# Transposed one-hots made once beside the second run and loaded in the attention layers, with the table store one batch earlier

### Which function is being tuned?

```python
x = _layernorm(x + rgcn(x))            # 8 relations, segment_sum over dst
x = _layernorm(x + sage(x))            # segment_sum over dst, L2 norm, batch norm, relu
x = _layernorm(x + gat(x))             # three of:
    feat = (h @ W).reshape(N, 4, 64)
    el, er = sum(feat * al), sum(feat * ar)
    e = leaky_relu(el[src] + er[dst], 0.2)
    ex = exp(e - segment_max(e, dst)[dst])
    a = ex / maximum(segment_sum(ex, dst)[dst], 1e-9)
    h = relu(segment_sum(a[:, :, None] * feat[src], dst) (+ h))
x = _layernorm(x + gcn(x))             # segment_sum(h[src] * norm, dst)
```

### What was edited?

Each piece of transposed one-hots (17 steps) is compared once, block by block, beside the second run, and stored to DRAM; in the attention layers SyncE loads a batch's 16 into one of two buffers, and VectorE's and GpSimd's comparisons there are gone. SyncE's wait ahead of a batch's loads is on `er_done` and no longer on `hott_ready`. The store of a finished block is asked for four batches behind, not five. ScalarE lowers the addresses of four steps together.

```diff
+HOTT = -(-S // NB)
+    hott_dram = nc.dram_tensor("hott_dram", (P, NB * HOTT * P), BF, kind="Internal").ap()
...
                 for i in range(NB):
                     after.act(act, i)
                     burst(done_by(i))
+                    after.act_end(act, i)
...
+        def load_piece(self, act, i):
+            act.dma_start(self.piece[:], dloc_dram[i * HOTT:(i + 1) * HOTT, :].rearrange("s e -> (s e)")
+                          .partition_broadcast(P)).then_inc(self.piece_in, 16)
...
+        def act_end(self, act, i):
+            act.wait_ge(self.piece_made, i + 1)
+            act.dma_start(hott_dram[:, i * HOTT * P:(i + 1) * HOTT * P], self.piece[:]).then_inc(self.piece_out, 16)
+            act.wait_ge(self.piece_out, 16 * (i + 1))
+            if i + 1 < NB:
+                self.load_piece(act, i + 1)
...
+            elif at == 9:
+                dve.wait_ge(self.piece_in, 16 * (i + 1))
+                nc.vector.tensor_tensor(self.piece[:], self.piece[:], ps[7][:, P:P + 1].to_broadcast([P, HOTT * P]),
+                                        ALU.is_equal).then_inc(self.piece_made, 1)
...
-    ASKED_BEHIND, KEPT_BEHIND, BEHIND = 1, 3, 5
+    ASKED_BEHIND, KEPT_BEHIND, BEHIND = 1, 3, 4
...
-        hot_t = sb(f"hott_{name}", [P, UG * P], BF, c)
-        dst_t = sb(f"dstt_{name}", [P, UG * P], BF, c)
+        hot_t = sb(f"hott_{name}", [P, 2, UG * P], BF, c)
...
-                k = KG - 1
-                pool.wait_ge(flags[k % GV], k // GV * 80 + 80)
-                pool.wait_ge(er_done, k)
-                nc.gpsimd.tensor_scalar(hot_t[:], dst_t[:], iota_p[:], None, ALU.is_equal).then_inc(last_hott, 1)
...
-                    if k:
-                        sp.wait_ge(hott_ready, k)
+                    if k >= 2:
+                        sp.wait_ge(er_done, k - 1)
+                    sp.dma_start(hot_t[:, k % 2, :], hott_dram[:, k * UG * P:(k + 1) * UG * P]).then_inc(hott_in[k % 2], 16)
                     if i:
                         sp.wait_ge(scans_done, k - (GV - 1))
-                    sp.dma_start(dst_t[:], dloc_dram[k * UG:(k + 1) * UG, :].rearrange("s e -> (s e)")
-                                 .partition_broadcast(P)).then_inc(flags[v], 16)
...
-                def edge_hots(k):
-                    dve.wait_ge(flags[k % GV], k // GV * 80 + 80)
-                    if k:
-                        dve.wait_ge(er_done, k)
-                    nc.vector.tensor_tensor(hot_t[:], dst_t[:], lane.to_broadcast([P, UG * P]),
-                                            ALU.is_equal).then_inc(hott_ready, 1)
...
-                    if n and n + 1 < KG - 1:
-                        edge_hots(n + 1)
...
                         if s % 4 == 0:
-                            steps = rows_of(act, regs, range(k * UG + s, k * UG + s + 4))
+                            steps = [[step_heads(a)[:, h, 0:DH] for h in range(H)]
+                                     for a in rows_of(act, regs, range(k * UG + s, k * UG + s + 4))]
+                            for j, parts in enumerate(steps):
+                                for a in parts if s + j in by_act(k) else ():
+                                    act.lower_ap(a)
...
                     if q == 0:
-                        if k == KG - 1:
-                            pe.wait_ge(last_hott, 1)
-                        else:
-                            pe.wait_ge(hott_ready, k + 1)
+                        pe.wait_ge(hott_in[k % 2], 16 * (k // 2 + 1))
```

More of the change, by code:

```diff
@@ L801, in _ @@
             def _(dve):
+                nc.vector.tensor_copy(ps[7][:, P:P + 1], iota_p[:])
                 nc.vector.tensor_copy(count, iota_f[:]).then_inc(counted, 1)
@@ L1007, in act @@
                 self.act_x(act, i + 1)
+        def act_end(self, act, i):
+            pass
         def act_last(self, act):
@@ L1101, in __init__ @@
             self.middle = sb("middle", [P, D], FP, c)
+            self.piece = sb("hott_piece", [P, HOTT * P], BF, c)
+            self.piece_in, self.piece_made, self.piece_out = (sem(f"{q}_a1") for q in ("piece_in", "piece_made", "piece_out"))
             self.less = sb("less_valid", [P, NBA], FP, c)
@@ L1113, in __init__ @@
                 "summed", "sq", "sq_summed", "less_made"))
+        def load_piece(self, act, i):
+            act.dma_start(self.piece[:], dloc_dram[i * HOTT:(i + 1) * HOTT, :].rearrange("s e -> (s e)")
+                          .partition_broadcast(P)).then_inc(self.piece_in, 16)
         def act_first(self, act):
+            self.load_piece(act, 0)
             act.wait_ge(self.degrees, 2)
@@ L1801, in aggregate_gat @@
         hot = sb(f"hot_{name}", [P, UG, P], FP, c)
-        hot_t = sb(f"hott_{name}", [P, UG * P], BF, c)
-        dst_t = sb(f"dstt_{name}", [P, UG * P], BF, c)
+        hot_t = sb(f"hott_{name}", [P, 2, UG * P], BF, c)
+        er3 = sb(f"er3_{name}", [P, NBA, H, 3], BF, c)
         marks = sb(f"marks_{name}", [UG * H, GV, 2, P], BF, c)
@@ L1822, in aggregate_gat @@
         tables_in = sem(f"tables_in_{name}")
-        names = ("step", "added", "hot", "hott", "filled", "framed", "window", "window_read", "elt", "ends", "rowsin", "copied", "carried", "flat", "init",
+        names = ("step", "added", "hot", "filled", "framed", "window", "window_read", "elt", "ends", "rowsin", "copied", "carried", "flat", "init",
                  "initread", "fwdtwo", "scans", "topt", "er", "erread", "zsummed", "zleaky", "zless", "zr", "ex",
                  "weightsin", "am", "fac", "facread", "rescaled", "scaled", "counted", "borders", "rest")
-        (step_done, added, hot_ready, hott_ready, el_filled, el_framed, window_done, window_read, elt_done, ends_ready, rows_in, ends_copied, carried, flat_ready,
+        (step_done, added, hot_ready, el_filled, el_framed, window_done, window_read, elt_done, ends_ready, rows_in, ends_copied, carried, flat_ready,
          init_ready, init_read, fwd2_done, scans_done, topt_done, er_done, er_read, z_summed, z_leaky, z_less, z_ready,
@@ L1829, in aggregate_gat @@
          rest) = (sem(f"{q}_{name}") for q in names)
-        scaled_by_pool, scaled_by_dve, hot_by_pool, last_hott = (sem(f"{q}_{name}") for q in (
-            "scaled_by_pool", "scaled_by_dve", "hot_by_pool", "last_hott"))
+        scaled_by_pool, scaled_by_dve, hot_by_pool = (sem(f"{q}_{name}") for q in (
+            "scaled_by_pool", "scaled_by_dve", "hot_by_pool"))
+        hott_in = [sem(f"hott_in_{name}{u}") for u in range(2)]
         flags = [sem(f"flags_{name}{v}") for v in range(GV)]
@@ L1841, in aggregate_gat @@
         R4 = UG * H
-        count, lane = ps[7][:, 0:P], ps[7][:, P:P + 1]
+        count = ps[7][:, 0:P]
         turned = ps[4]
@@ L1962, in _ @@
                 nc.vector.tensor_copy(part(0), er_all[:]).then_inc(er_parts, 1)
-                nc.vector.tensor_copy(lane, iota_p[:])
                 nc.vector.tensor_copy(count, iota_f[:]).then_inc(counted, 1)
@@ L2066, in within_rows @@
                     v = k % GV
-                    dve.wait_ge(flags[v], k // GV * 80 + 80)
+                    dve.wait_ge(flags[v], k // GV * 64 + 64)
                     dve.wait_ge(elt_done, k + 1)
@@ L2155, in accs @@
                     return ahead(dve, regs, k * 4 + q, sums_of)
-                edge_hots(0)
                 dve.wait_ge(tables_in, 32)
@@ L2166, in _ @@
                 edge_sums(0)
-                edge_hots(1)
                 logits(0)
@@ L2252, in _ @@
                             for h in range(H):
-                                ins = nc.scalar.mul(step_heads(weighed[:, s, :])[:, h, 0:DH], step_heads(steps[s % 4])[:, h, 0:DH],
+                                ins = nc.scalar.mul(step_heads(weighed[:, s, :])[:, h, 0:DH], steps[s % 4][h],
                                                     ex[:, k % GV, s, h:h + 1])
@@ L2268, in el_of_edges @@
                 def el_of_edges(k):
-                    pe.wait_ge(flags[k % GV], k // GV * 80 + 80)
+                    pe.wait_ge(flags[k % GV], k // GV * 64 + 64)
                     pe.wait_ge(window_read, k + 1)
@@ L2300, in er_of_edges @@
                     for s in range(q * 4, q * 4 + 4):
-                        ins = nc.tensor.matmul(er_bank[:, s * 3 * H:(s + 1) * 3 * H], hot_t[:, s * P:(s + 1) * P],
+                        ins = nc.tensor.matmul(er_bank[:, s * 3 * H:(s + 1) * 3 * H], hot_t[:, k % 2, s * P:(s + 1) * P],
                                                er_rows[s % 4], start=True, stop=True)
@@ L2507, in build @@
     er_all = right("er_all", [P, NBA, H], FP, ctx)
-    er3 = right("er3", [P, NBA, H, 3], BF, ctx)
     w_g0, gam, bet = right("wg0", [P, 2, D + 2 * H], FP, c_g0), right("gam", [P, D], FP, c_g0), right("bet", [P, D], FP, c_g0)
```

### What does the profiler show before the change?

The page is one execution under the profiler, slowest core; times in us unless marked ns, Lnnn a source line. Parts: engine busy times, 40 slices in busy tenths (PEclk is TensorE's granted clock), DMA queues, the critical chain, the costliest instruction groups (busy, mean ns, idle before and its releaser), DMA issues. The chain is left out here.

```text
span 7001.0 us, 129668 instructions
## 1 busy us (share of the span) xinstructions
PE 5141.7 (73%) x17468; PEld 3026.2 (43%) x17468; DVE 4655.9 (67%) x12475; ACT 2635.3 (38%) x10329; POOL 4470.3 (64%) x4726
## 2 busy tenths in 40 slices
PE   9977777777777578777767777767776776667666
PEld 4444555444333344444434444434444444344333
DVE  5155565555555688888878888878676676655555
ACT  3310000000000366767646777747566565200000
POOL 0067777677777276767567777747565564577776
PEclk9988888777888777778767778867666667777777
DMA  6544444433333455555435555524444443344443
GB/s 202 155 132 123 123 123 122 115 109 109 109 109 109 128 142 144 149 146 145 122 106 140 141 146 141 146 74 138 118 125 119 113 125 100 115 117 116 116 116 107
DMA packets 491034, 881.28 MB, mean 126 GB/s; under 512 B 141017, under 2 KB 322546, under 8 KB 490073
## 3 DMA queue, kind: packets, MB, share of 16 engines
q0 software_dynamic: 220816, 608.37, 31.8%
q1 hardware_dynamic: 232144, 232.88, 10.9%
q10 hardware_dynamic: 37242, 31.74, 1.5%
HBM read 757.78 MB, written 114.77 MB: 125 GB/s over the span
## 5 line engine op out<-in xcount | busy, mean ns | idle before, releaser
L1879 POOL DMA_INDIRECT rows_a<-table,rows_tile x2310 | 2211.9, 958 | 1184.9 <-PE ps L2341 615.0
L915 PE MATMUL ps<-rows_a,hot_a 128*128 x4980 | 1873.7, 500 | 764.1 <-DMA rows_a<-table,rows_tile 370.3
L2341 PE MATMUL ps<-weighed_a,hot_a 128*128 128x260 f32 x4980 | 2055.6, 535 | 103.3 <-ACT weighed_a L2253 87.8
L2253 ACT ACTIVATE weighed_a<-rows_a,ex_a 128x64 f32 x8532 | 2071.8, 334 | 58.4 <-issue 39.1
L830 DVE TENSOR_TENSOR agg<-agg,ps 128x256 f32 (+1 forms) x2490 | 1044.4, 419 | 1178.6 <-PE ps L915 1106.5
L760 POOL DMA_INDIRECT rows_a<-table,rows_tile x1489 | 1410.5, 947 | 476.0 <-issue 270.8
L915 PEld LDWEIGHTS ps<-rows_a,hot_a 128*128 128x128 f32 x4980 | 1032.0, 238 | 1529.9 <-DVE agg L830 854.3
L2147 DVE TENSOR_TENSOR agg<-agg,ps 128x260 f32 x2490 | 1032.2, 415 | 315.5 <-PE ps L2341 194.9
L2341 PEld LDWEIGHTS ps<-weighed_a,hot_a 128*128 128x128 f32 x4980 | 1076.7, 250 | 309.9 <-issue 175.6
L760 POOL DMA_INDIRECT rows_a<-table,row x759 | 721.3, 950 | 231.8 <-issue 152.1
L814 DVE TENSOR_TENSOR hot_a<-ps,dloc 128x1024 f32<-128x1024 f32 x312 | 379.3, 1217 | 0.0
(11 more groups left out here) (365 smaller groups left out, 4527.5 us busy)
## 6 DMA issues: line engine op xcount, KB each, us to landing
rows_a<-table SPq DMA_DIRECT2D x6528, 1.0 KB
dstt_a<-dloc_dram SPq DMA_DIRECT2D x156, 512.0 KB
rows_a<-table SPq DMA_DIRECT2D x4608, 1.0 KB
rows_a<-table,rows_tile POOLq DMA_INDIRECT x3799, 3.3
table<-ob SPq DMA_DIRECT2D x48, 1024.0 KB, 4.4
rows_a<-table ACTq DMA_DIRECT2D x2304, 1.0 KB
table<-ob_n SPq DMA_DIRECT2D x98, 130.0 KB
rows_a<-table,row POOLq DMA_INDIRECT x759, 3.7
```

What stands on the lines that cost most here:

```text
L915: nc.tensor.matmul(ps[n % banks][:, 0:width], hot[:, m % nbuf, j, :], mine[n % 4], start=True, stop=True).then_inc(step_done, 1)
L1879: nc.gpsimd.indirect_dma_start(out=rows[:, t % GRING, :], out_offset=None, in_=table, in_offset=bass.IndirectOffsetOnAxis(ap=index[:, t:t ...
L2253: ins = nc.scalar.mul(step_heads(weighed[:, s, :])[:, h, 0:DH], step_heads(steps[s % 4])[:, h, 0:DH], ex[:, k % GV, s, h:h + 1])
L2341: nc.tensor.matmul(ps[j % banks][:, 0:W4], hot[:, j, :], weighed[:, j, :], start=True, stop=True).then_inc(step_done, 1)
```

### How fast was the old version?

| | |
|---|---|
| median of three | 7011.75 us |
| profiled execution | 7002.83 us, span 7001.0 us |
| TensorE busy | 5141.7 us, 73% |
| VectorE busy | 4655.9 us, 67% |
| GpSimd busy | 4470.3 us, 64% |
| ScalarE busy | 2635.3 us, 38% |
| HBM | 757.78 MB read, 114.77 MB written |

### Faster or slower?

Change in run time: -4.1%.

The changed kernel takes 6719.65 us (6713.75 to 6732.05, four runs) against 7009.11 us for the kernel before, timed beside it: ratio 0.9592, 95% interval 0.9575 to 0.961. The forecast was 6730 us in a range from 6650 to 6830.

The account below looks back on a forecast made before the run. GpSimd's gathers were taken to bound the first two attention layers, ScalarE's copy-out behind a late store the third. 7012 - 172 (third) - 130 (first two) + 15 (second run) = 6725 us; predicted 6730, range 6650 to 6830.

Parts of the forecast that it names:

- The late store: Third attention layer: the store, asked one batch earlier, lands in time, taking off all TensorE's copy-out wait, 3.4 us a batch.
- The third layer's sum: Third layer: 3.4 us store wait plus 0.9 us comparison a batch, over about 37 slow batches: 160 to 185 us.
- The gather floor in the first two layers: First two layers: GpSimd's gathers and their issue bound a step at 1.25 us against 1.32, saving 65 us a layer.
- The second run: Second plain run: 49 added comparisons, 118 us of VectorE, and 27 MB stored, charged 15 us as VectorE idles there.

### Why was the prediction right in the total, and where its steps missed?

The forecast was 6730 us and the measurement 6720 us. The main cause of the gain is that the one-hots are made ahead, with SyncE's wait for the comparison gone: with the store's constant alone put back, the changed kernel takes 6721 us, so these keep the whole gain. Two effects are in it. First, ScalarE no longer waits, batch by batch, for the table store of two blocks earlier. This wait by itself has a price: asking for that store one batch earlier in the kernel before, with nothing else changed, took it from 7001 to 6825 us, 176 us. Second, with that wait gone, the one-hots made ahead, and SyncE's earlier wait with them, give 199 us more (6825 to 6626 us, both with addresses one by one); TensorE waited 203.5 us in all for comparisons before, and 32.3 us, in 3 waits, for loaded one-hots after. Computing ScalarE's addresses together, the third part of the change, gives 94 us back (6626 to 6720 us). The constant, which removes ScalarE's wait in the kernel before, is worth nothing that was measured inside this change. Which share belongs to the comparison that VectorE no longer makes and which to SyncE's earlier wait, no run separates.

**The late store.** The prediction took all of TensorE's wait for the copy-out off the third layer because the store now lands in time. The store does land in time: ScalarE waited 132.4 us for it in the third layer before and 1.3 us after, and the store alone is worth 136 us in that layer. But not all of TensorE's wait went. It was 128.9 us before and 57.7 us after; with the store alone moved it was 5.9 us, and in the changed kernel with addresses one by one 41.8 us. What is left is a wait for the copy-out itself and not for a store. With an operation of the old comparison's length put back on VectorE it is shorter, 26.4 us in place of 57.7 and 4.6 in place of 41.8; why ScalarE comes late to the copy then was not tried.

**The third layer's sum.** Predicted 160 to 185 us from wait and comparison together, measured 110. The failed step is one that was never priced: ScalarE's addresses. Computed one by one they make the third layer 48.5 us shorter, 1129.5 us, or 159 us below before, which is the low end of the sum. Its two terms then come out at 136 us for the store, against 3.4 us in 37 batches or 126 us, and 22 us for the one-hots made ahead (1151.8 to 1129.5 us), against 0.9 us a batch or 33 us.

**The gather floor in the first two layers.** Predicted 1.25 us a step, 20.0 us a batch, and so 65 us a layer; measured 96.7 and 72.4 us, at 19.3 us a batch in the first (1001.1 us for 830 steps). The failed step is "1 tile in 62 gathered elsewhere, so 1.25 us a step". A tile serves more than one step where two blocks meet in it, and GpSimd gathers only 770 tiles for 830 steps. At 1.27 us each (100 us for 79 gathers) that is 975 us a layer. The limit itself is real: in the changed kernel the gathers of the first two layers took 978 and 975 us with no gap over 0.3 us. With the addresses one by one the two layers' sums took 976.0 and 973.7 us, right at it; with the addresses together 1001.1 and 1004.7 us, as the last sums trail the last gather by 60 and 65 us and not by 34 and 33. So the unpriced addresses cost 25 and 31 us here too. A stretch of the kernel with addresses one by one (us, then busy and count of the gathers, granted clock, DMA share, GB/s):

```profile
3300.00:3400.00 100.00, 76.08 (x79) 0.90 0.58 160
```

**The second run.** Charged 15 us for 118 us of VectorE and 27 MB stored. The first attention sum starts 2.4 us later in the profiles compared; over the five kernels that have the new comparisons it starts at 2462.5 to 2474.0 us, against 2460.1 to 2462.0 us in the three that have not, so the cost lies between nothing and 14 us. The reason given holds, that VectorE idles there: its idle time ahead of the plain runs' sums fell from 1178.6 to 925.8 us.

**The total.** The measured parts are -169 for the first two layers against -130, -110 for the third against -172, +2 for the second run against +15, and -8 between the layers. Two misses of about 40 and 60 us had opposite signs, so that the total came within some 10 us of the forecast is luck.

**What stays open.** The parts do not add up. An operation of the old comparison's length, put back on VectorE, costs 122 us with the addresses together and 264 us with them one by one, and neither is the price of the comparison itself: the kernel before with the store moved makes the real one and takes 6825 us, where the changed kernel with that operation and addresses one by one takes 6890 us. The clock moves along: the sum's matmul takes 469 ns without the operation and 551 ns with it, at granted clocks of 0.89 and 0.72 in the first layer. Whether the lower clock makes the loop longer or the longer loop lowers the clock was not tried. The page "TensorE: Matmul & The Clock Gate" of the Trainium skill, in the section "What's actually happening" of its part on the clock gate, says that the throttled rate is the default and activity releases it. By the matmuls done from 2600 to 3400 us the rows agree in direction, 2792 at 0.89 against 2446 at 0.72. By TensorE's busy time they do not: it was busy for 610.36 us at the higher clock and for 660.73 us at the lower, as slow matmuls are themselves longer.

### What carries over to other kernels?

A buffer that waits for its own store costs the loop where the engine that feeds the sums is held by it: look for a DMA as the releaser of a copy-out, and move the request, not the engine's work (176 us for one constant). Price it by the wait of the engine behind: in the first layer ScalarE waited 106.9 us in 600 for the store but TensorE 29.9 us for ScalarE's weighing, and moving the store gained 24 us there, against 136 us in the third layer, where TensorE waited 75.4 us in 600 for the copy-out. Address work in bulk belongs where the engine is covered by queued work, not right behind the operation that starts the loop: 0.77 us there cost 0.60 us in each batch on average. Before an issue rate is called a floor, count the issues for the work, not the steps. An operation put back to price another one prices itself: hold it against a kernel that still has the real one (6890 and 6825 us here).

### What did the runs show of the hardware?

- ScalarE's address computing is visible time. Sixteen register-based addresses ahead of the first use added 0.77 us (1.10 against 0.33 us), an estimate of 51 ns each for fifteen more. In the changed kernel those of a batch's second half, behind queued work, add nothing that the timeline shows; put into the kernel before, where ScalarE has just waited for a store, they add about 0.8 us too.
- TensorE's granted clock changes within a batch of 19 to 21 us between 0.50 and 1.00, the levels of 1.2 and 2.4 GHz, and the two matmuls of one sum take 1.21 us at one and 0.70 us at the other. Two stretches of 1 us of the changed kernel (granted clock third column from the end), in both of which TensorE was busy throughout:

```profile
2906.00:2907.00 1.00, 1.00 (x3) 0.37 (x2) 1.00 (x3) 0.66 (x3) 0.71 (x1) 0.50 0.75 229
...
2914.00:2915.00 1.00, 1.00 (x6) 0.50 (x4) 0.76 (x3) 1.00 (x6) 0.94 (x1) 1.00 0.48 136
```

- GpSimd's indirect gathers of 128 rows, where no gap is longer than 0.3 us, follow each other at 1.27 us: 0.96 us busy and some 0.30 us between them, 770 in 975 to 978 us in the first two layers of the changed kernel, with the addresses together or one by one.
- SyncE is nearly full too. In the first layer of the kernel with addresses one by one it waited 19 us in 600 us (11.3 and 7.8 us, in its own waits) and made some 41 requests in each batch, and the 32 for rows took 10.74 us in the batch shown last:

```profile
SPq L711 <- PE ps L2347: 11.3, 8, 1.9
SPq L1945 <- PE ps L2307: 7.8, 7, 2.7
```

```profile
2910.33 10.74 SPq L715 DMA_DIRECT2D rows_a<-table  x32
```
